# Second expert layer of a one-core hybrid layer: batch 3 computed densely by all eight experts instead of through tiles

## The edit

Batches 0 to 2 of the second layer stay as they are. Batch 3 is neither ranked nor sent nor loaded, kept or fetched. Its turned lines `hfs` are used where they lie: for each of 8 experts and each half of 512 lines (16 units, m = 2e + u) TensorE multiplies w1 of the expert with 512 lines (`unit_hidden`: 2 matmuls of 512 columns), VectorE does relu over 128 x 1024 (`unit_relu`), ACT squares in place (`unit_squares`), TensorE multiplies with w2 (`unit_product`: 8 matmuls of 128 columns), and VectorE adds the result to x with a gate for each line (`unit_add`: 4 instructions of 128 x 128). The gate, which `gates` writes to `place`, is the weight of the line for this expert, zero if it isn't chosen. `unit_hidden(0)` and `(1)` stand between the last results of batch 2; the results of batches 1 and 2 are added beside units 4 to 7 and 10 to 13.

```diff
+ROUTED = (B, B - 1)
+UNITS = 2 * E
+        units = [pbf[:, CH * BLK * r:CH * BLK * (r + 1)].rearrange("p (c n) -> p c n", c=CH) for r in range(2)]
+        def unit_banks(m):
+            return six[:, 4 * (m % 2):4 * (m % 2) + CH, :]
+        def unit_result(m):
+            return big[:, 3, :] if m % 2 else acc[:]
...
-                for m in range(RGROUPS * B):
+                for m in range(RGROUPS * ROUTED[f]):
...
+                if f and b == 2:
+                    pl.wait_ge(G_("rows_turned"), 2 * beside_index(1, B - 1) + 2)
...
             send(1, 2)
-            fetch_batch(1, 0)
-            send(1, 3)
-            for b in range(1, B):
+            for b in range(ROUTED[1]):
                 fetch_batch(1, b)
...
+            def unit_squares(m):
+                act.wait_ge(G_("rlp_done"), unit_count(m))
+                act.activation(units[m % 2], units[m % 2], ACT.Square).then_inc(G_("sqp_done"), 1)
...
+            def gates():
+                for k in range(2):
+                    ins = dve.tensor_tensor(hot[:, k], hot[:, k], pw[:, B - 1, k, :].rearrange("p (t o) -> p t o", o=1)
+                                            .broadcast_to([P, TPB, E]), ALU.mult)
+                link(ins)
+                link(dve.tensor_tensor(place[:], hot[:, 0], hot[:, 1], ALU.add))
+            def unit_relu(m):
+                dve.wait_ge(G_("hidp_done"), unit_count(m))
+                if m >= 2:
+                    dve.wait_ge(G_("yp_done"), unit_count(m - 2))
+                dve.tensor_scalar(units[m % 2], unit_banks(m), 0.0, None, ALU.max).then_inc(G_("rlp_done"), 1)
+            def unit_add(m):
+                e, u = divmod(m, 2)
+                dve.wait_ge(G_("yp_done"), unit_count(m))
+                if m >= 2:
+                    dve.wait_ge(G_("yg_stored"), unit_added(m - 2))
+                for i in range(TPK):
+                    c = TPK * u + i
+                    xt = x[:, (B - 1) * L + c * D:(B - 1) * L + (c + 1) * D]
+                    ins = dve.scalar_tensor_tensor(out=xt, in0=unit_result(m)[:, i * D:(i + 1) * D],
+                                                   scalar=place[:, c, e:e + 1], in1=xt, op0=ALU.mult, op1=ALU.add)
+                ins.then_inc(G_("mixed" if e == E - 1 else "yg_stored"), 1)
+            def whole_experts():
+                for m in range(UNITS + 2):
+                    if m < UNITS:
+                        unit_relu(m)
+                    if 4 <= m < 8:
+                        add_results(1, 1, (m - 4) // 2, ((m - 4) % 2,))
+                    elif 10 <= m < 14:
+                        add_results(1, 2, (m - 10) // 2, ((m - 10) % 2,))
+                    if m >= 2:
+                        unit_add(m - 2)
...
+            def unit_hidden(m):
+                e, u = divmod(m, 2)
+                if m == 0:
+                    pe.wait_ge(G_("rlp_done"), PAIRS * sum(ROUTED) - 1)
+                    pe.wait_ge(G_("rows_stored"), 2 * beside_index(1, B - 1) + 2)
+                elif m == 1:
+                    pe.wait_ge(G_("lines_stored"), RGROUPS * sum(ROUTED))
+                    pe.wait_ge(G_("d2_ready"), 2 * B)
+                else:
+                    pe.wait_ge(G_("rlp_done"), unit_count(m - 2))
+                for c in range(CH):
+                    ins = pe.matmul(unit_banks(m)[:, c, :], w1s[:, e * HID + c * P:e * HID + (c + 1) * P],
+                                    hfs[:, u * BLK:(u + 1) * BLK], start=True, stop=True)
+                ins.then_inc(G_("hidp_done"), 1)
+            def unit_product(m):
+                e = m // 2
+                pe.wait_ge(G_("sqp_done"), unit_count(m))
+                pe.wait_ge(G_("yg_stored"), unit_added(m - 2) if m >= 2 else RGROUPS * sum(ROUTED))
+                for i in range(TPK):
+                    for c in range(CH):
+                        ins = pe.matmul(unit_result(m)[:, i * D:(i + 1) * D], units[m % 2][:, c, i * P:(i + 1) * P],
+                                        w2s[:, e * CH + c, :], start=(c == 0), stop=(c == CH - 1))
+                ins.then_inc(G_("yp_done"), 1)
...
-                        elif k in (12, 13):
+                        elif k in (12, 13) and f == 0:
                             batch_rank(f, route, (k - 12,))
...
             experts(1)
+            for m in range(UNITS):
+                if m + 2 < UNITS:
+                    unit_hidden(m + 2)
+                unit_product(m)
```

More of the change, by code:

```diff
@@ L423, in pair_count, with unit_count, unit_added @@
             return PAIRS * (n // RGROUPS) + min(PAIRS, 2 * (n % RGROUPS) + 2)
+        def unit_banks(m):
+            return six[:, 4 * (m % 2):4 * (m % 2) + CH, :]
+        def unit_result(m):
+            return big[:, 3, :] if m % 2 else acc[:]
+        def unit_count(m):
+            return PAIRS * sum(ROUTED) + m + 1
+        def unit_added(m):
+            return RGROUPS * sum(ROUTED) + m + 1
         def wait_kept(engine, f, b):
@@ L439, in routed_beside @@
             for b, first in ((3, 7 if f else 5),):
-                if 0 <= s - first <= 15:
+                if 0 <= s - first <= (14 if f else 15):
                     yield b, s - first
@@ L1086, in square_pair @@
                 act.activation(sqs[:, n % 3, 0:w], rls[:, n % 2, 0:w], ACT.Square).then_inc(G_("sqp_done"), 1)
+            def unit_squares(m):
+                act.wait_ge(G_("rlp_done"), unit_count(m))
+                act.activation(units[m % 2], units[m % 2], ACT.Square).then_inc(G_("sqp_done"), 1)
             def experts(f):
                 lines_out(f, 0, 0)
-                for s in range(PAIRS * B):
+                for s in range(PAIRS * ROUTED[f]):
                     b, q = divmod(s, PAIRS)
-                    if q % 2 == 0 and s + 2 < PAIRS * B:
+                    if q % 2 == 0 and s + 2 < PAIRS * ROUTED[f]:
                         lines_out(f, *divmod(s // 2 + 1, RGROUPS))
@@ L1204, in _ @@
             experts(1)
+            for m in range(UNITS):
+                unit_squares(m)
         @block.vector
@@ L1611, in experts @@
                     stage_weights(f, m)
-                for s in range(PAIRS * B):
+                for s in range(PAIRS * ROUTED[f]):
                     b, q = divmod(s, PAIRS)
                     relu_pair(f, b, q)
-                    if s % 2 and s // 2 + STAGED - 1 < RGROUPS * B:
+                    if s % 2 and s // 2 + STAGED - 1 < RGROUPS * ROUTED[f]:
                         stage_weights(f, s // 2 + STAGED - 1)
@@ L1633, in experts @@
                             batch_weights(f, route)
+                        elif k == 14 and f:
+                            gates()
                         elif k in (14, 15):
@@ L1638, in experts @@
                     if f:
-                        for batch, start in ((0, 25), (1, 41)):
-                            if 0 <= s - start < 4:
-                                add_results(1, batch, (s - start) // 2, ((s - start) % 2,))
+                        if 0 <= s - 25 < 4:
+                            add_results(1, 0, (s - 25) // 2, ((s - 25) % 2,))
                         continue
@@ L1831, in _ @@
             experts(1)
-            for b in range(2, B):
-                for u in range(2):
-                    add_results(1, b, u)
+            whole_experts()
         @block.tensor
@@ L2035, in experts @@
                 find_experts(f, 0, 1)
-                for s in range(PAIRS * B):
+                for s in range(PAIRS * ROUTED[f]):
                     b, q = divmod(s, PAIRS)
-                    if q % 2 == 0 and s + 2 < PAIRS * B:
+                    if q % 2 == 0 and s + 2 < PAIRS * ROUTED[f]:
                         turn_lines(f, *divmod(s // 2 + 1, RGROUPS))
-                    elif q % 2 and s + 3 < PAIRS * B:
+                    elif q % 2 and s + 3 < PAIRS * ROUTED[f]:
                         find_experts(f, *divmod((s + 3) // 2, RGROUPS))
```

12 lines of the change are left out of this document (7 added, 5 removed).

## The computation

```
x = x + attn_a(layernorm(x))     # mean-field rotation and codebook, RMS norm
x = x + ffn(layernorm(x))        # first expert layer
x = x + attn_b(layernorm(x))     # 16-head attention, head size 8
x = x + ffn(layernorm(x))        # second expert layer
```

```
logits = einsum('btd,ed->bte', x, router_w)             # E = 8
top_vals, top_idx = top_k(logits, 2); top_w = softmax(top_vals)
h = square(relu(einsum('nd,edh->enh', xf, w1)))         # w1[e]: 128 x 256
y = einsum('enh,ehd->end', h, w2)                       # w2[e]: 256 x 128
out[n] = sum over the two chosen experts k of top_w[n,k] * y[top_idx[n,k], n]
```

## Where the time went without the edit

| | us |
|---|---|
| runs (3) | 1101.62, 1103.66, 1105.91; median 1103.66 |
| the profiled execution, its own time | 1099.18 |
| its span in the profile | 1097.4 |
| time around the span (1099.18 - 1097.4) | 1.78 |

### Its profile

The page is one execution under the profiler, slowest core; times in us unless marked ns, Lnnn a source line. Parts: engine busy times, 40 slices in busy tenths (PEclk is TensorE's granted clock), DMA queues, the critical chain, the costliest instruction groups (busy, mean ns, idle before and its releaser), DMA issues.

```text
span 1097.4 us, 23130 instructions
## 1 busy us (share of the span) xinstructions
PE 922.2 (84%) x8466; PEld 524.6 (48%) x8466; DVE 890.4 (81%) x1870; ACT 732.3 (67%) x1453; POOL 477.9 (44%) x703
## 2 busy tenths in 40 slices
PE   2862889855899999999999999999999999999650
PEld 1352889852334434443444443443444434699650
DVE  6478768639999999999989999989999994578342
ACT  3232355430599989889887989887889998645320
POOL 3026676655655556116501416631411211526674
PEclk9865899975699999999999999999999998999885
DMA  7351445472100222100221200131110001246452
GB/s 242 108 175 46 131 124 167 136 266 101 42 18 5 78 82 82 42 3 5 73 87 42 85 8 10 66 108 46 54 45 8 15 8 51 73 117 169 139 152 66
DMA packets 96497, 89.80 MB, mean 82 GB/s; under 512 B 17021, under 2 KB 79616, under 8 KB 96258
## 3 DMA queue, kind: packets, MB, share of 16 engines
q1 hardware_dynamic: 88194, 71.54, 20.6%
q0 software_dynamic: 8192, 16.79, 5.3%
HBM read 44.98 MB, written 43.25 MB: 80 GB/s over the span
## 4 chain that ended last, share of the span: by engine, by line
PE 37%; DVE 32%; POOL 10%; issue 8%; ACT 6%; DMA 5%; SPq 1%; DVEq 0%; POOLq 0%; ACTq 0%
DVE mxp L1710 23%; PE acc L2223 12%; PE six L2182 8%; POOL xs L644 4%; ACT PB L1195 3%; POOL hbs L653 3%; PE misc L2182 3%; PE six L2012 2%; DMA hbs<-yd,dest 1%; PE six L2195 1%; PE six L2144 1%; PE acc L2207 1%; PE six L1948 1%; DMA SC<-yd,dest 1%; ACT SC L1182 1%
## 5 line engine op out<-in xcount | busy, mean ns | idle before, releaser
L1710 DVE TENSOR_REDUCE mxp<-six 128x2 f32<-128x1024 f32 x512 | 589.2, 1214 | 26.6 <-PE six L2195 25.4
L1195 ACT ACTIVATE PB<-six 128x512 f32<-128x512 f32 x688 | 388.7, 598 | 52.3 <-PE six L2182 29.2
L2223 PE MATMUL acc<-PB,Vg 128*32 128x256 f32 x3920 | 316.2, 394 | 15.0 <-ACT SC L1182 15.0
L2195 PE MATMUL six<-K,Q 32*128 32x512 f32 x1024 | 265.3, 517 | 27.3 <-DVE mxp L1710 16.8
L2182 PE MATMUL six<-Q,K 32*128 32x512 f32 x688 | 275.5, 503 | 0.0
L1195 ACT ACTIVATE PB<-misc 128x512 f32<-128x512 f32 x336 | 201.0, 598 | 58.3 <-PE misc L2182 39.3
L2182 PEld LDWEIGHTS six<-Q,K 32*128 32x128 f32 x688 | 110.9, 185 | 150.1 <-ACT PB L1195 82.7
L2182 PE MATMUL misc<-Q,K 32*128 32x512 f32 x336 | 168.4, 501 | 0.0
L644 POOL DMA_INDIRECT xs<-hbs,dest x128 | 127.0, 992 | 77.7 <-DVE dest L1520 40.4
L2223 PEld LDWEIGHTS acc<-PB,Vg 128*32 128x32 f32 x3920 | 78.3, 108 | 134.2 <-issue 79.3
L1086 ACT ACTIVATE PB<-PB 128x512 f32<-128x512 f32 x96 | 58.6, 612 | 101.2 <-DVE PB L1548 100.1
(11 more groups left out here) (328 smaller groups left out, 988.8 us busy)
## 6 DMA issues: line engine op xcount, KB each, us to landing
yd<-PB SPq DMA_DIRECT2D x40, 256.0 KB
kq<-parts SPq DMA_DIRECT2D x16, 512.0 KB, 2.9
K<-kq SPq DMA_DIRECT2D x16, 512.0 KB, 3.7
Q<-kq SPq DMA_DIRECT2D x16, 512.0 KB, 4.6
xs<-turned SPq DMA_DIRECT2D x4, 1472.0 KB, 12.1
K<-xs SPq DMA_DIRECT2D x20, 256.0 KB, 4.5
Q<-xs SPq DMA_DIRECT2D x20, 256.0 KB, 4.0
kq<-parts SPq DMA_DIRECT2D x16, 256.0 KB, 3.5
```

What stands on the lines that cost most here:

```text
L1195: act.activation(PB[:, s % 3, j, :], scores, ACT.Exp).then_inc(G_("act_taken"), 1)
L1710: dve.reduce_max(dst, taken_slot("max", s, i).rearrange("p (a n) -> p a n", a=2), AX.X).then_inc(G_("max_taken"), 1)
L2195: ins = pe.matmul(slot[:, c * BLK:(c + 1) * BLK], Q[rows, G % NG, t * P:(t + 1) * P], K[rows, G % NG, th * BLK:(th + 1) * BLK], start=True ...
L2223: ins = pe.matmul(acc[RB * j:RB * (j + 1), n], Vg[:, G % 2, t, j, :], PB[:, s % 3, j, n], start=(t == 0 and half == 0), stop=(t == TPB - 1 ...
```

## Expected

GpSimd's queue of indirect DMAs was taken to bound the last stage. Last product at 1078.0, additions to 1079.3, plus 5.59 gave span 1084.9, 12.5 less; carried to the median, 1091.2, range 1085 to 1099.

## On the chip

The kernel now needs 1.2% less time.

| | before | after |
|---|---|---|
| device time, us, median of 20 runs each | 1103.18 (1090.64 to 1112.77) | 1089.49 (1078.25 to 1097.7) |
| ratio | | 0.9878, 95% interval 0.9852 to 0.9904 |
| profiled execution, us | 1099.18 | 1084.74 |
| its span, us | 1097.4 | 1082.6 |
| mean granted clock | 0.914 | 0.930 |

The change makes the kernel 1.2% faster, by 13.7 us between the medians. The forecast was 1091 in a range of 1085 to 1099.

The account below looks back on a forecast made before the run.

Parts of the forecast that it names:

- TensorE ready, and the last pairs: TensorE before the units: ready at 1017.35, then 3.12 us of batch 2's last pairs, so units start at 1020.5.
- A unit: TensorE's dense work for batch 3: hidden part 1.71 us, product 1.79, together 3.50, times 16 is 56.0.
- The hand-off: Passing units between TensorE, VectorE and ACT: VectorE needs 2.4 or 3.5 us against 3.50; costed at nothing.
- the ring: Product, relu, square, until product m + 2 may start: 2.8 us, covered by 5.2 us of other TensorE work.
- GpSimd: Its fetch queue: batch 1 some 23.6 us, done by about 1031; batch 2 over by about 1054; off the path.
- the end behind the last addition: Store of x and what follows VectorE's last addition: stays 5.59 us, from 1079.3 to a span of 1084.9.
- From the profile to the median: Profiled execution forecast at 1086.7; the 4.5 us between profiled execution and median carried over, giving 1091.2.
- (a): Rival in the units: TensorE waits for relu, square or result bank, costing 3 to 8 us, 1094 to 1099; chance 0.12.
- (b): Rival: TensorE's clock falls within the dense stretch; 10 us spell gives 1096, half the work 1119; chance 0.08.
- (c): Rival in the hidden parts: 512-column matmuls are cheaper, 0.92 us for a unit, time 1085; chance 0.04.
- (d): Rival at unit 10: batch 2's fetch is late, VectorE and TensorE stand 2 to 6 us, 1093 to 1097; chance 0.05.
- (e): Rival: the gain is eaten by something no view shows, time within 0.5%, near 1101; chance 0.06.

Follow-up runs that it names:

- e6_relu2: The changed kernel with every unit's relu done twice, once into a tile that isn't read; stage 147.6 us, 9.1 more.
- e5_delay: The kernel before with about 2.8 us of small VectorE operations ahead of the last additions; stage 153.0 us against 153.4.
- e4_late_fetch: The changed kernel with one more GpSimd indirect DMA, issued near the end into a tile nobody reads; stage 144.6 us, 6.0 more.
- no send: The kernel before without the send of batch 3 in the second layer; stage 137.1 us, 16.3 less.
- half: Between both kernels: half of batch 3's lines sent, multiplied as tiles and fetched, half through 8 dense units; 1078.21 us, ratio 0.9790 to the kernel before.

## Review

### Why the prediction was right

The forecast's mechanism held: GpSimd's queue left the path, TensorE took it over at 3.5 us for each unit. One term of the sum, the end of the span, rested on a wrong idea and was off by 3.2 us. Its steps in order:

- *TensorE ready, and the last pairs*: first unit forecast at 1020.5, measured 1020.43.
- *A unit*: hidden 1.71 forecast, 1.72 measured; product 1.79 and 1.79. The float32 records with only four stationary columns in the earlier trace rows gave the price of those with 128 exactly. 16 units and the two results between them: forecast 1020.5 to 1078.0, 57.5; measured 1020.43 to 1079.04, 58.6.
- *The hand-off*: DVE and ACT cost nothing in the units, as forecast. A heavy unit's 3.5 us on VectorE against 3.50 on TensorE was a narrow escape, with 0 to 0.20 us of idle time left. e6_relu2 showed both sides of it.
- *A term missed*: the last product waits for its square. The prediction had worked out the ring as 2.8 us and set it against a cover of 5.2 in every unit, but in the last one the cover is a single product of 1.79. It started 1077.00 - 1074.33 = 2.67 us behind the one before, 0.88 more than 1.79 (0.73 by the profile, which models the ends), and ended at 1079.0 instead of 1078.0. The 0.2 allowed for start-up was not seen. The last addition came at 1080.20 for 1079.3, +0.9.
- *GpSimd*: last issue forecast near 1051, measured at 1047.71, some 3 us earlier. The forecast carried over the 23.6 us of batch 1's fetch, which was not the "unbroken file" that the prediction calls it: its entries waited up to 3.39 us for earlier ones to land. In the changed kernel this fetch started at 1006.93 and took 20.1 us (to 1027.05), with next to no such waits. Batch 2's rows were in by about 1050, 8 us ahead of their addition in unit 10. It lay off the path either way, as forecast.
- *The term that was mis-sized*: the end behind the last addition, carried over as 5.59, is 2.4. e5_delay and e4_late_fetch show that the 5.59 was the reach of GpSimd's last indirect DMA, not of the last store. That is 3.2 us. With the +0.9, the stage came out 2.3 us shorter than forecast: span 1082.6 for 1084.9. The two errors had opposite signs, which is luck.
- *From the profile to the median*: the forecast took 12.5 off 1103.66. The medians differ by 13.7, the stages by 14.9; with a 95% interval of 10.6 to 16.3 us for the ratio the medians can't tell these apart. The carry-over from one profiled execution to a median had no ground but habit: the profiled run lay 4.5 us below the median of 3 runs, 4.0 below that of 20, and after the change 4.75 below. These agree by chance, with runs that spread over 22 us.
- The "4 x 6 loads and stores" that the prediction lets go are 6 loads and 6 stores; no sum uses them.

The rivals. (a) the hand-off didn't pace the units; 1.2 us more on VectorE in each unit (e6_relu2) was enough to make it real. (b) the clock did not fall: 1.00 throughout the dense stretch. (c) wide matmuls are not cheaper. The group of the changed kernel that holds all 64 records (busy us, mean ns):

```profile
L2108 PE MATMUL six<-parts,w1s 128*128 128x512 f32 x64 | 30.1, 593 | 0.0
```

Four follow each other every 0.43 us (1.72 / 4), against 0.111 for one of 128 columns (1.79 / 16 = 0.112): 3.9 times, with 128 stationary columns as with 4. The sustained figures of the Trainium skill ("TensorE: Matmul & The Clock Gate", section "Back-to-back issue gap"), 81 ns at 128 and 131 ns at 512 columns, a ratio of 1.6, for which that section names no data type, are not borne out for these float32 matmuls; the ratio of its isolated formula is. (d) the fetch of batch 2 was not late: unit 10 found it there. (e) the gain was not eaten.

### What to carry to other kernels

A queue of GpSimd's indirect DMAs has a price per entry, here 1.25 to 1.28 us each for 128 lines, and waits for landings come on top; where TensorE stands idle beside it, dense arithmetic without any routing can be the faster way. Here a split between both was better still, since each takes the other's slack. Two resources that need the same time per step (here 3.50 and 3.5 us) hide each other and leave next to nothing: price the next edit at nearly its full length (here 1.0 us of 1.2). Before carrying the end of a span over to another kernel, ask what it hangs on: compare it with the last entry of every queue, not only with the last instruction.

### What the runs showed of the hardware that I had not expected

The end of the program lies about 9.5 us behind the end of GpSimd's last indirect DMA instruction, in all five kernels where that came late: 9.49 (before), 9.5 (no send), 9.53 (late fetch), 9.44 (delay), 9.41 (half). The data of that DMA is there long before: in the kernel before it landed at 1089.4, 8 us ahead of the end. In the changed kernel and without the fetch of batch 3 the last issue lies 34 and 10.9 us before the end, and the span ends 2.4 to 2.5 us behind the last addition. What happens in the 9.5 us no view shows. In all five kernels the last of these DMAs landed 2.4 to 2.5 us after its issue, so that 9.5 us from the instruction's end and 8 us from the landing can't be told apart, and whether a plain DMA or another instruction of GpSimd has the same reach wasn't tried.
